# A bound of two on the indirect transfers in flight, and new orders of the work, in an attention and mixture-of-experts layer

### What does this kernel compute?

```python
B, T, C, H = 8, 512, 128, 16            # head width 8; queries and keys have 3 numbers a head
n = layernorm(x)
q3, k3, v = n @ wq, n @ wk, n @ wv      # split by head
scores = (q3 . k3) * scale + (q3 . dir_h) * (k3 . dir_h)        # causal
x = x + softmax(scores) @ v @ wo
n = layernorm(x)
shared = gelu(n @ Wfc_s + bfc_s) @ Wproj_s + bproj_s            # hidden 512
p = softmax(n @ Wr)                                             # 8 experts
keep the 2 largest of p, divided by their sum, as gate
routed = sum over e of gate[:, e] * (gelu(n @ Wfc[e] + bfc[e]) @ Wproj[e] + bproj[e])
x = x + shared + routed
```

### Which lines change?

Two waits are added. In a batch's sending, a tile from the second on waits until the tiles before it have landed; in its fetching likewise, except for the last batch. So at most the two transfers of one tile are in flight within a batch's sending or fetching. The orders of all five engines are new. In GpSimd's, most of the sending steps have other steps (masks for the most part) between them, and so have the first fetches. In the orders of TensorE, ScalarE, VectorE and SyncE the same steps stand in other places; of those lists only GpSimd's is shown here, in part. In TensorE's, the step RK of batch 7 (the ranks, ahead of its sending) follows YB.1.10 where it followed YB.1.13, HB.1.15 and H.7.0. GpSimd's list ends with GA.7.0 GA.6.3 GA.7.1 where it ended with GA.6.3 GA.7.0 GA.7.1.

```diff
--- before.py
+++ after.py
...
 POOL_ORDER = """
-    MK.2.7 N2.1.0 MK.2.4 MK.2.6 BS.1.0 MK.2.5 MK.2.8 MK.2.10 MK.2.11 SC.1.0 SC.1.1 SC.1.2 MK.2.9 SC.1.3
-    MK.2.12 MK.2.14 MK.2.13 MK.2.15 VX.3.0 MK.3.0 N2.2.0 MK.3.2 MK.3.1 MK.3.3 MK.3.7 BS.2.0 MK.3.4 MK.3.6
...
-    MK.4.10 MK.4.8 VX.5.0 MK.5.2 MK.5.7 MK.5.4 N2.4.0 MK.5.6 MK.5.0 MK.5.1 MK.5.3 BS.4.0 MK.5.5 SQ.7.0
-    MK.5.12 SC.4.0 SC.4.1 SC.4.2 SC.4.3 MK.5.11 MK.5.14 MK.5.13 MK.5.15 MK.5.10 MK.5.8 MK.5.9 SK.7.0 VX.6.0
-    MK.6.2 MK.6.0 MK.6.1 MK.6.6 MK.6.3 N2.5.0 BS.5.0 MK.6.4 SC.5.0 SC.5.1 SC.5.2 SC.5.3 MK.6.5 MK.6.7
-    MK.6.12 MK.6.14 MK.6.15 MK.6.11 MK.6.9 MK.6.10 MK.6.8 MK.6.13 MK.7.2 VX.7.0 MK.7.4 MK.7.6 MK.7.7 N2.6.0
-    MK.7.5 MK.7.3 BS.6.0 MK.7.0 SC.6.0 SC.6.1 MK.7.1 SC.6.2 SC.6.3 MK.7.10 MK.7.8 GA.0.0 MK.7.11 GA.0.1
-    GA.0.2 GA.0.3 MK.7.9 GA.1.0 GA.1.1 GA.1.2 GA.1.3 MK.7.12 GA.2.0 MK.7.13 MK.7.15 MK.7.14 GA.2.1 GA.2.2
-    GA.2.3 GA.3.0 N2.7.0 GA.3.1 GA.3.2 GA.3.3 GA.4.0 BS.7.0 GA.4.1 SC.7.0 SC.7.1 SC.7.2 SC.7.3 GA.4.2 GA.4.3
-    GA.5.0 GA.5.1 GA.5.2 GA.5.3 GA.6.0 GA.6.1 GA.6.2 GA.6.3 GA.7.0 GA.7.1 GA.7.2 GA.7.3
...
+    MK.4.11 MK.4.8 MK.4.9 SC.3.0 SC.3.1 MK.4.4 SC.3.2 MK.4.6 MK.4.7 MK.4.5 SC.3.3 MK.4.14 MK.4.15 SQ.6.0
+    MK.4.12 MK.5.3 MK.4.13 SK.6.0 VX.5.0 MK.5.4 MK.5.6 MK.5.5 MK.5.7 N2.4.0 MK.5.0 BS.4.0 MK.5.2 SK.7.0
+    MK.5.1 SQ.7.0 SC.4.0 MK.5.8 MK.5.11 MK.5.10 SC.4.1 MK.5.9 MK.5.15 SC.4.2 MK.5.12 MK.5.14 SC.4.3 MK.5.13
+    VX.6.0 MK.6.4 MK.6.7 MK.6.6 MK.6.5 N2.5.0 BS.5.0 SC.5.0 MK.6.12 SC.5.1 MK.6.14 SC.5.2 MK.6.15 SC.5.3
+    MK.6.13 MK.6.2 MK.6.0 MK.6.1 MK.6.3 MK.6.8 MK.6.11 MK.6.9 MK.6.10 VX.7.0 N2.6.0 BS.6.0 SC.6.0 SC.6.1
+    SC.6.2 SC.6.3 GA.0.0 MK.7.4 MK.7.6 MK.7.0 GA.0.1 MK.7.3 MK.7.2 MK.7.1 MK.7.5 GA.0.2 MK.7.7 GA.0.3 MK.7.8
+    MK.7.9 MK.7.11 GA.1.0 MK.7.10 MK.7.12 GA.1.1 GA.1.2 MK.7.13 MK.7.14 MK.7.15 GA.2.0 GA.2.1 GA.1.3 N2.7.0
+    GA.2.2 BS.7.0 GA.2.3 GA.3.0 SC.7.0 SC.7.1 SC.7.2 SC.7.3 GA.3.1 GA.3.2 GA.3.3 GA.4.0 GA.4.1 GA.4.2 GA.4.3
+    GA.5.0 GA.5.1 GA.5.2 GA.5.3 GA.6.0 GA.6.1 GA.6.2 GA.7.0 GA.6.3 GA.7.1 GA.7.2 GA.7.3
 """
...
@@ -764,6 +763,9 @@
                 if g >= 2:
                     last = pairs_in(g - 2) - 1
                     pool.wait_ge(xblk_turned, nth("XT", g - 2, last))
+
+                if i > 0:
+                    pool.wait_ge(rows_sent[b % NX2], 16 * (2 * NT * (b // NX2) + 2 * i))
                 for k in range(2):
                     pool.indirect_dma_start(
                         out=xs[g % 2], out_offset=bass.IndirectOffsetOnAxis(ap=row[:, b % 2, k, i:i + 1], axis=0),
@@ -778,6 +780,9 @@
                 pool.wait_ge(from_ready, nth("SL", b))
                 half_of, j = i // (NT // 2), i % (NT // 2)
                 wait_earlier(pool, out_ready, nth("CB", b - 1, half_of))
+
+                if i > 0 and b < B - 1:
+                    pool.wait_ge(got_rows[(i - 1) // (NT // 2)], 16 * (NT * b + 2 * ((i - 1) % (NT // 2) + 1)))
                 for k in range(2):
                     pool.indirect_dma_start(
                         out=got[:, half_of, k, j, :], out_offset=None,
```

More of the change, by code:

```diff
@@ L65 @@
[L65 to L74, removed]
@@ new lines @@
+    M.1.4@4 TM.0.3@6 M.1.2@2 PV.0.2@7 M.1.3@0 PV.0.1@6 TP.0.2@7 E.0.22@2 E.0.18@4 E.0.20@0 TP.0.1@6 E.0.21@2
+    TM.1.0@7 M.1.17@6 E.0.23@7 M.1.6@4 E.1.0@0 E.0.19@2 E.1.5@6 M.1.23@7 E.1.1@4 M.1.7@0 E.1.4@2 TQ.2.0@7
+    PV.0.3@5 E.1.3@0 E.1.2@2 M.1.10@4 TP.0.3@6 M.1.9@0 M.1.8@2 TK.2.0@7 PV.1.0@5 TO.0.0@6 TM.1.1@7 M.1.13@2
+    M.1.16@0 E.1.7@4 PJ.0.0@6 E.1.10@2 E.1.6@4 E.1.9@0 TP.1.0@6 E.1.11@7 M.1.12@2 E.1.8@4 M.2.11@6 M.1.14@0
+    TQ.2.1@5 M.1.15@2 M.2.5@6 TK.2.1@7 M.1.18@0 M.1.19@4 M.1.22@2 T2.0.0@6 QKV.3.0@7 M.1.21@0 RL.0.0@6
@@ new lines @@
+    M.1.20@2 H.0.0@5 H.0.2@6 H.0.1@4 M.2.6@0 H.0.3@5 PV.1.1@6 RK.0.0@5 Y.0.0@4 TM.1.3@6 Y.0.1@4 TM.1.2@5
+    E.1.18@2 E.1.19@0 E.1.23@6 Y.0.2@4 TP.1.1@7 Y.0.3@4 E.1.22@2 E.1.20@0 M.2.17@7 E.1.21@4 M.2.23@6
+    E.1.12@2 E.1.13@0 QKV.3.1@6 E.1.16@4 E.1.14@2 T1.4.0@7 E.1.15@0 M.2.7@2 E.1.17@5 PV.1.3@4 M.2.10@0
+    PV.1.2@6 TP.1.3@7 M.2.8@2 TP.1.2@6 M.2.9@4 M.2.0@0 TQ.3.0@7 TO.1.0@6 M.2.1@2 M.2.4@0 PJ.1.0@6 M.2.2@4
+    TM.2.1@7 TK.3.1@6 TK.3.0@7 E.2.6@2 E.2.11@6 E.2.7@4 E.2.10@2 M.2.3@0 TQ.3.1@6 E.2.8@4 E.2.9@0 M.2.12@2
@@ new lines @@
+    M.2.13@4 M.2.16@0 TM.2.0@7 M.2.14@2 T2.1.0@6 M.2.15@0 RL.1.0@6 H.1.3@7 H.1.2@5 H.1.0@6 PV.2.1@4 RK.1.0@6
+    H.1.1@7 TP.2.1@5 E.2.0@2 E.2.1@0 Y.1.0@6 E.2.4@4 Y.1.1@6 E.2.2@2 Y.1.2@6 E.2.3@4 Y.1.3@6 E.2.5@7
+    M.2.18@2 TM.2.2@5 M.2.19@0 M.3.5@6 QKV.4.0@7 M.2.22@2 PV.2.0@5 M.2.20@0 E.2.12@2 TP.2.0@6 E.2.13@4
+    E.2.16@0 E.2.15@2 M.3.23@6 E.2.17@7 M.2.21@4 E.2.14@2 M.3.1@0 QKV.4.1@5 TM.2.3@7 M.3.0@2 PV.2.2@4
+    E.2.18@0 E.2.19@2 TP.2.2@6 E.2.22@4 E.2.20@0 T1.5.0@6 E.2.21@2 M.3.11@7 E.2.23@5 M.3.17@4 M.3.4@2
@@ new lines @@
+    M.3.15@4 M.4.17@7 QKV.5.0@6 M.4.0@0 E.3.19@2 E.3.22@4 M.4.1@2 M.4.4@0 TM.3.2@7 M.4.2@4 M.4.3@2 E.3.21@0
+    E.3.20@4 M.4.13@0 M.4.12@2 E.3.17@7 E.3.12@4 PV.3.3@7 E.3.13@0 E.3.16@4 TP.3.3@6 E.3.14@2 E.3.15@0
+    T1.6.0@7 TM.4.0@6 M.4.16@4 M.4.14@0 TK.5.0@6 TK.5.1@7 M.4.15@2 M.4.6@4 PV.3.2@6 M.4.7@0 E.4.0@2 E.4.1@4
+    E.4.5@6 TP.3.2@7 E.4.4@0 M.4.10@2 TO.3.0@6 E.4.2@4 TQ.5.0@7 E.4.3@0 M.4.8@2 PJ.3.0@6 M.5.5@7 M.4.9@2
+    TM.4.2@6 M.4.18@4 QKV.6.0@7 M.4.19@0 PV.4.0@6 M.4.22@4 E.4.12@0 E.4.16@2 T2.3.0@6 E.4.17@7 M.4.20@0
@@ new lines @@
+    TP.4.0@6 E.4.13@4 E.4.14@2 RL.3.0@7 E.4.15@0 M.4.21@4 M.5.7@2 M.5.1@0 H.3.3@6 PV.4.2@7 H.3.0@6 RK.3.0@7
+    TP.4.2@5 H.3.2@4 M.5.4@2 H.3.1@6 M.5.2@0 TM.4.1@7 M.5.11@4 Y.3.0@6 M.5.3@2 Y.3.1@6 E.4.7@0 E.4.6@4
+    E.4.10@2 Y.3.2@6 QKV.6.1@7 E.4.8@0 Y.3.3@6 E.4.9@4 M.5.6@0 E.4.11@6 M.5.10@2 TM.4.3@5 T1.7.0@4 M.5.8@0
+    TQ.5.1@6 M.5.9@2 M.5.0@0 PV.4.1@6 M.5.23@4 E.4.22@2 E.4.18@0 E.4.23@6 TM.5.0@5 TP.4.1@4 E.4.19@2
+    M.5.17@6 E.5.5@7 E.4.20@0 M.5.19@4 E.4.21@2 M.5.22@0 TM.5.1@6 M.5.15@4 M.5.18@2 TQ.6.1@7 M.5.20@0
@@ new lines @@
+    PV.4.3@6 M.5.21@2 TK.6.1@7 TK.6.0@6 E.5.9@0 TP.4.3@5 E.5.6@2 QKV.7.0@7 TO.4.0@6 E.5.7@4 M.5.12@2
+    PJ.4.0@6 E.5.10@4 E.5.11@7 E.5.8@0 M.5.13@2 TM.5.3@5 QKV.7.1@6 E.5.0@0 TQ.6.0@7 M.5.16@4 M.5.14@0
+    E.5.1@2 PV.5.1@7 E.5.4@2 E.5.2@4 T2.4.0@6 TP.5.1@7 E.5.3@0 M.6.3@2 RL.4.0@6 TM.5.2@7 H.4.3@5 H.4.0@6
+    H.4.1@7 M.6.6@0 H.4.2@5 RK.4.0@6 CT.0.0@7 PV.5.0@4 Y.4.0@5 E.5.12@2 E.5.13@0 E.5.17@7 Y.4.1@5 TP.5.0@6
+    Y.4.2@5 E.5.16@2 E.5.14@0 Y.4.3@5 TQ.7.0@6 E.5.15@2 M.6.7@0 M.6.10@4 M.6.11@6 E.5.18@2 M.6.8@0 E.5.23@7
@@ new lines @@
+    M.6.9@4 E.5.19@2 PV.5.2@7 E.5.22@0 E.5.20@4 TP.5.2@6 E.5.21@2 M.6.17@7 TM.6.1@6 M.6.14@0 M.6.12@4
+    M.6.13@2 TK.7.0@6 M.6.15@0 TK.7.1@7 M.6.18@4 PV.5.3@6 M.6.19@2 E.6.6@4 TP.5.3@6 E.6.7@0 E.6.11@7 E.6.8@2
+    M.6.22@4 TO.5.0@6 E.6.9@0 E.6.10@2 M.6.23@7 XT.0.0@6 PJ.5.0@5 M.6.20@2 HB.0.0@6 XT.0.1@7 HB.0.1@5
+    PV.6.1@4 HB.0.2@6 YB.0.0@7 TP.6.1@5 HB.0.3@6 YB.0.1@7 XT.0.2@5 M.6.21@0 YB.0.2@6 HB.0.4@7 YB.0.3@6
+    HB.0.5@5 XT.0.3@6 TM.6.3@7 T2.5.0@4 XT.0.4@6 M.6.16@2 YB.0.4@6 H.5.0@7 YB.0.5@6 HB.0.6@7 H.5.2@6
@@ new lines @@
+    HB.0.7@5 H.5.3@7 XT.0.5@6 H.5.1@4 YB.0.6@6 HB.0.8@7 YB.0.7@6 HB.0.9@5 RL.5.0@6 HB.0.10@7 YB.0.8@6
+    E.6.18@0 YB.0.9@6 HB.0.11@5 XT.0.6@4 E.6.19@2 Y.5.0@7 YB.0.10@5 RK.5.0@6 YB.0.11@5 HB.0.12@4 XT.0.7@6
+    HB.0.13@5 Y.5.1@7 XT.0.8@6 Y.5.2@7 E.6.22@0 HB.0.14@6 YB.0.12@5 Y.5.3@7 YB.0.13@5 HB.0.15@7 E.6.21@2
+    XT.0.9@6 E.6.23@5 M.6.0@0 YB.0.14@6 HB.0.16@7 YB.0.15@6 E.6.20@0 HB.0.17@5 M.6.1@2 XT.0.10@6 M.6.5@7
+    M.7.11@4 HB.0.18@5 YB.0.16@6 M.6.4@2 YB.0.17@6 PV.6.3@7 M.6.2@0 HB.0.19@6 TQ.7.1@7 XT.0.11@5 HB.0.20@4
@@ new lines @@
+    YB.0.18@6 TM.6.0@7 HB.0.21@5 E.6.0@2 E.6.1@0 YB.0.19@6 E.6.4@4 YB.0.20@7 XT.0.12@6 YB.0.21@7 E.6.2@2
+    E.6.3@4 TP.6.3@6 E.6.5@7 M.7.0@0 TM.6.2@6 M.7.6@2 HB.0.22@5 M.7.10@0 HB.0.23@6 PV.6.0@7 XT.0.13@6
+    HB.0.24@5 YB.0.22@6 TP.6.0@7 YB.0.23@6 HB.0.25@7 E.6.12@2 HB.0.26@6 XT.0.14@7 YB.0.24@5 E.6.13@0
+    YB.0.25@5 HB.0.27@7 M.7.12@2 XT.0.15@5 E.6.17@4 HB.0.28@6 M.7.15@2 YB.0.26@7 M.7.23@5 YB.0.27@7
+    HB.0.29@5 E.6.14@2 HB.0.30@7 XT.0.16@6 M.7.18@0 YB.0.28@5 M.7.17@6 YB.0.29@5 E.6.15@0 HB.0.31@6 E.6.16@2
@@ new lines @@
+    HB.0.32@7 XT.0.17@5 M.7.19@0 M.7.5@4 YB.0.30@6 M.7.22@0 HB.0.33@7 YB.0.31@6 XT.0.18@5 HB.0.34@4 PV.6.2@6
+    YB.0.32@7 TP.6.2@6 HB.0.35@5 TO.6.0@6 YB.0.33@7 XT.0.19@5 YB.0.34@4 HB.0.36@6 PJ.6.0@7 HB.0.37@5
+    YB.0.35@4 XT.0.20@6 M.7.20@0 YB.0.36@7 M.7.21@2 YB.0.37@7 M.7.16@4 HB.0.38@6 M.7.13@0 T2.6.0@7 M.7.14@2
+    HB.0.39@6 RL.6.0@7 XT.0.21@5 M.7.8@0 HB.0.40@6 YB.0.38@7 H.6.3@5 HB.0.41@4 YB.0.39@7 XT.0.22@6 M.7.9@2
+    M.7.1@0 RK.6.0@4 YB.0.40@7 HB.0.42@6 YB.0.41@7 HB.0.43@5 CT.1.0@6 H.6.0@7 XT.0.23@4 M.7.4@0 YB.0.42@5
@@ new lines @@
+    HB.0.44@7 YB.0.43@5 HB.0.45@6 H.6.2@7 HB.0.46@5 YB.0.44@6 M.7.2@2 YB.0.45@6 M.7.7@0 YB.0.46@7 H.6.1@6
+    M.7.3@4 TM.7.1@7 Y.6.0@6 E.7.6@2 E.7.7@0 E.7.10@4 TM.7.0@7 Y.6.1@6 Y.6.2@6 E.7.0@2 E.7.1@0 Y.6.3@6
+    E.7.2@4 E.7.3@2 E.7.5@6 E.7.4@0 E.7.8@4 TM.7.2@6 XT.1.0@7 E.7.9@2 HB.1.0@6 E.7.11@7 HB.1.1@5 TM.7.3@4
+    PV.7.0@4 YB.1.0@6 E.7.12@0 E.7.13@2 E.7.15@4 TP.7.0@7 E.7.14@0 YB.1.1@6 E.7.17@7 E.7.16@2 PV.7.1@6
```

(47 more changed lines are left out.)

219 lines of the change are left out of this document (64 added, 155 removed).

### What does the profiler show before the change?

How to read it: one execution, slowest core, us unless ns; L and a number is a source line. 1 busy time by engine, 2 the same in 40 slices (tenths; PEclk the granted TensorE clock), 3 DMA queues, 4 the chain that set the end, 5 groups by cost and what they waited for, 6 DMA issues and landing times.

```text
span 732.8 us, 15600 instructions
## 1 busy us (share of the span) xinstructions
PE 606.0 (83%) x5166; PEld 450.4 (61%) x5166; DVE 419.7 (57%) x1135; ACT 417.9 (57%) x735; POOL 329.6 (45%) x441
## 2 busy tenths in 40 slices
...
GB/s 159 30 175 211 239 278 253 95 17 30 1 6 36 34 1 38 15 9 2 184 94 192 220 201 218 201 236 219 157 237 98 170 164 227 215 146 252 243 163 49
DMA packets 64734, 100.99 MB, mean 138 GB/s; under 512 B 9276, under 2 KB 50016, under 8 KB 64224
## 3 DMA queue, kind: packets, MB, share of 16 engines
q1 hardware_dynamic: 60560, 91.60, 40.8%
...
...
## 4 chain that ended last, share of the span: by engine, by line
PE 41%; DVE 21%; ACT 14%; another core or an unknown queue 9%; issue 9%; POOL 3%; DMA 2%; SPq 1%; POOLq 0%; DVEq 0%; ACTq 0%
DVE negmax L1002 10%; PE banks L1308 7%; PE banks L1387 6%; PE banks L1395 5%; PE banks L1278 5%; PE banks L1290 5%; ACT hblk L906 4%; PE banks L1229 4%; ACT probs L868 4%; PE banks L1370 3%; ACT L906 2%; ACT L868 2%; PE banks L1280 2%; PE banks L1365 2%
## 5 line engine op out<-in xcount | busy, mean ns | idle before, releaser
L1002 DVE TENSOR_REDUCE negmax<-banks 128x2 f32<-128x1024 f32 (+3 forms) x192 | 193.5, 1039 | 58.7 <-PE banks L1280 55.6
L744 POOL TENSOR_SCALAR_AFFINE_SELECT probs<-probs 128x512 f32<-128x512 f32 x128 | 80.0, 638 | 233.4 <-ACT probs L868 233.0
L868 ACT ACTIVATE probs<-banks 128x1024 f32<-128x1024 f32 (+2 forms) x192 | 158.4, 887 | 35.2 <-PE banks L1290 18.6
L906 ACT ACTIVATE hblk<-banks,wcur 128x128 f32<-128x128 f32 x340 | 95.3, 375 | 99.3 <-PE banks L1387 75.7
L1278 PE MATMUL banks<-kpad,qst 128*128 128x512 bf16 (+3 forms) x512 | 117.0, 304 | 13.6 <-issue 5.3
L1395 PE MATMUL banks<-wcur,hblk 128*128 128x128 f32 x680 | 101.8, 295 | 13.2 <-issue 7.0
L1290 PE MATMUL banks<-qmst,kpad 128*128 128x384 bf16 (+3 forms) x512 | 96.5, 305 | 14.4 <-ACT probs L868 5.6
L1387 PE MATMUL banks<-xblkT,wcur 128*128 128x128 f32 x680 | 100.7, 297 | 7.2 <-ACT probs L868 5.0
L1395 PEld LDWEIGHTS banks<-wcur,hblk 128*128 128x128 f32 x680 | 91.1, 206 | 23.5 <-issue 12.2
L1387 PEld LDWEIGHTS banks<-xblkT,wcur 128*128 128x128 f32 x680 | 91.7, 209 | 12.5 <-ACT probs L868 5.7
L782 POOL DMA_INDIRECT got<-ys,from_row x64 | 60.8, 950 | 81.3 <-DMA ys<-yblk 44.9
...
## 6 DMA issues: line engine op xcount, KB each, us to landing
...
```

Of the source, the lines that this page charges most:

```text
L744: pool.affine_select(out=v, in_=v, compare_op=ALU.is_ge, fill=0.0, base=0, pattern=[[0, R], [1, P]], channel_multiplier=-1).then_inc(maske ...
L868: nc.scalar.activation(probs[:, g % 2, heads[0]:heads[-1] + 1, PCOL[tiles]:PCOL[tiles] + P * tiles], unit_view(PLACE["E", b, n], tiles), A ...
L906: ins = nc.scalar.activation(hblk[:, k % 3, q, :], one(PLACE["HB", g, s])[:, P * q:P * q + P], ACT.Gelu_apprx_tanh, bias=wcur[:, k % NW, 2 ...
L1002: dve.tensor_reduce(negmax[:, g, tiles - 1, heads[0]:heads[-1] + 1], unit_view(PLACE["M", b, n], tiles), AX.X, ALU.max, negate=True).then_ ...
```

### How long did it take before?

| | |
|---|---|
| time, median of 3 runs | 733.23 us (732.42 to 738.27) |
| the profiled execution's own time | 734.51 us |
| its span | 732.8 us |
| TensorE busy | 606.0 us, 83% |
| VectorE busy | 419.7 us, 57% |
| ScalarE busy | 417.9 us, 57% |
| GpSimd busy | 329.6 us, 45% |
| sending rows (line 768), 64 transfers | 63.2 us busy on GpSimd, 987 ns each |
| fetching rows (line 782), 64 transfers | 60.8 us busy on GpSimd, 950 ns each |
| packets of the direct and the indirect queue | 40.8% and 3.8% of 16 DMA engines' span |
| chain that ended last | TensorE 41%, VectorE 21%, ScalarE 14%, another core or an unknown queue 9%, issue 9% |

### Faster or slower?

Faster: a run takes 3.2% less time than it did.

The changed kernel takes 712.16 us (707.19 to 718.88, 10 runs) against 735.68 us (730.74 to 738.27, 10 runs) for the kernel before, timed beside it. The ratio is 0.9681 with a 95% interval of 0.9649 to 0.9714: faster by 3.2%, or 23.5 us. 719 us with a range of 700 to 743 had been predicted, against a time before of 733.

A forecast was written before the change was run, and what follows sets the result against it. TensorE was taken to set the pace, its gaps near bursts of indirect transfers being what matters. The sum was 733 less 19, plus 5, giving 719 us, range 700 to 743.

The forecast's parts named there:

- TensorE stands still near bursts of indirect transfers: Near the end of nearly every eight-transfer GpSimd burst TensorE was said to idle, for instance 3.86, 4.97 and 3.52 us.
- data or instructions queue behind the transfers: Guessed reason for TensorE's stalls near the bursts: its supply waits behind a backlog of indirect transfers.
- the price: Gain from keeping the backlog at two, with masks between pairs: roughly half to two thirds of the stalls, 16 to 22 us.
- some 33 us of stalls counted near the bursts: TensorE stalls seen around 226, 296, 355, 413, 542, 644, 685 and 700 us, together about 33 us.
- the masks would no longer stand behind eight issues: On GpSimd, the change also frees masks from waiting behind eight transfer issues; no time was given.
- The cost of pacing: A pair must land before the next: about 4 us at batch 7's sending, partly covered, and about 3 us at the end.
- The landing time: A transfer lands 2.48 us after its issue begins when little else runs.
- about 15 from the quiet landing time: Four pairs in a row, as at batch 7's sending, were to take about 15 us where they took 10.
- about three were forecast: At the end, batch 6's last fetch now stands between those of batch 7: about 3 us more.
- 5 us either way: Allowance for the new orders elsewhere, which may give or take 5 us.

### Why was the prediction right in time and side, and wrong in its reason?

**The main cause of the outcome is the order of GpSimd's work together with the orders fitted around it, not the bound on transfers in flight.** With the new orders and neither wait the kernel takes 0.963 of the time before (709.92 us), as fast as with both waits (0.968) or a little faster. With both waits in the old orders it takes 1.031 (760.44 us). With the new orders, no waits and the sending of six batches (0 to 5) put back in one piece, it takes 0.997. Holding the sending apart in the old orders alone gives 0.993. The measured sign of it is TensorE's idle times of over 1 us between 120 and 420 us, where most of the rows of these six batches are sent: 23.4 us in the kernel before, 8.7 us with the new orders alone, 26.7 us with the new orders and the sending in one piece. With them went time at the lower clock: over the whole run TensorE was busy at 1.2 GHz for 65.6 us before, for 39.3 us in the changed kernel and for 40.8 us with the new orders alone.

**That TensorE stands still near bursts of indirect transfers was right; what came late there was signals.** The prediction guessed that data or instructions queue behind the transfers. The trace of the kernel before shows signals instead: ScalarE and VectorE got word of matmuls finished by 410.6 us only at 415, and 67 of TensorE's signals were over 1 us late, against 8 in the changed kernel. Which shared path holds the signals up no run shows. It isn't the number of transfers, since the changed kernel starts the same 128; whether it is how many are in flight or how closely they follow each other, the runs don't separate.

**The step that failed is the price: 16 to 22 us for the stalls that the bound removes.** That was half to two thirds of some 33 us of stalls counted near the bursts. With the new orders in place, adding both waits brought nothing (709.92 us without them, 712.16 us with them). Putting the wait into the sending alone, in the old orders, took the late signals away from seven bursts, and the kernel stayed at 1.004 of the time before: between 120 and 420 us 19.3 us of stalls (idle times of over 1 us) then stood ahead of the step that needs the masks, where it had been 3.9 us. In the new orders the sending of these six batches in one piece costs 3.4 points, of which 2.4 remained (0.9802 against 0.9563) when half the transfers were replaced by other work of GpSimd, so that at most four of a batch were in flight and no signal was late by over 1 us there, while GpSimd was occupied nearly as long. So, as an estimate for the new orders, some 2.4% of 735 us, about 17 us, is the blocking of GpSimd with the lower clock that follows its stalls, and about 1%, 7 us, what is left for the late signals of these batches; each is known to 6 or 7 us. A stall that a row shows isn't the time that its removal gives: a second wait can lie under the first.

**A term left at nothing outweighed the one that was priced.** The prediction said in passing that the masks would no longer stand behind eight issues, and gave it no time. With the eight in one piece and half of them mere filler, TensorE waited 4.92 us for masks at 133.65 us, in one burst; with both waits in the old orders it waited 7.95 us at 376.34 us. These are parts of GpSimd's eight or more microseconds passed on to the step that multiplies by the values. How much the blocking cost in the kernel before isn't known: only 3.9 us of its 23.4 us of stalls stood ahead of that step, and the three longest stood in bursts among late signals. The blocking showed there only when the late signals were gone.

**The cost of pacing was taken too low, and so the waits' own balance came out wrong.** The landing time was read from the quiet end of the kernel, 2.48 us from the start of an issue. There it holds in the changed kernel as well, here in the chain of waits that ended last:

```profile
681.16 2.56 DMA got<-ys,from_row
...
685.74 2.48 DMA got<-ys,from_row
...
695.24 2.49 DMA got<-ys,from_row
...
703.72 2.50 DMA got<-ys,from_row
```

By the Trainium skill (DMA: Bandwidth & Descriptors, "Anatomy of one DMA — SWDGE (gpsimd) path") a transfer from GpSimd takes about 2.0 us and its bytes over 436 GB/s, which for the 64 KB of one of these is 2.15 us as an estimate; the quiet rows, 2.48 to 2.56 us, are a little above it. At batch 7's sending the same chain shows about twice that, while the experts' weights stream in and the DMA engines are busy for 0.71 and 0.85 of the time (600 to 605 us and 607 to 613 us, against 0.19 to 0.32 around the quiet rows):

```profile
600.92 4.63 DMA xs<-x2n,row
...
607.62 5.07 DMA xs<-x2n,row
...
614.76 4.68 DMA xs<-x2n,row
```

Batch 7's sending therefore took about 26 us, where the prediction had reckoned about 15 from the quiet landing time, and TensorE waited for its rows (timeline of TensorE, changed kernel):

```profile
628.94 0.66 PE L1234 MATMUL banks<-ident,xblk 128*128 128x128 f32 x2 [5.61 <-DMA xblk<-xs]
```

At the end, TensorE's last matmul starts 29 us before the end of the span and no longer 19, ten more where about three were forecast. With the new orders and neither wait it is 22 us, so some three of the ten come with the orders and seven with the waits: the fetches of the last batches follow each other one landing at a time. That the waits have a use is shown by the kernel that waits only ahead of a batch's third tile: 0.944 (695.01 us), against 0.968 with waits at every tile and 0.963 with none. It breaks up the long bursts near the end, in which signals were up to 12.73 us late without waits (5.63 us with it), and waits for fewer landings; and TensorE was busy at 1.2 GHz for 21.8 us only, against 40.8 us without waits. How its gain divides among these wasn't tried.

**Right in the end for the wrong mix.** 14 us were forecast and 23.5 us measured. The forecast had a gain from the bound and a small loss from pacing. In fact the two waits together brought nothing in the new orders (0.968 with, 0.963 without), and the gain came from the orders, for which 5 us either way had been allowed. How much of it belongs to which engine's order wasn't tried beyond GpSimd's.
